# Line buffers of a Toeplitz stage stored with their 32 channels innermost

## What was changed

Both line buffers change their order in the free axis from (channel, line) to (line, channel), with the 32 channels innermost. The four transposes, the matmuls and the copies address the same elements as before. The transposes' line-buffer side is now contiguous; the matmul's moving operand steps 32 words (128 bytes) from line to line. ScalarE's copies into `xw` keep their order of elements and write with that step; those into `xh` take four channels of a line at a time, read PSUM with a step of 128 words and write runs of four words.

```diff
-        xw = region[1].rearrange("p (s n) -> p s n", s=SB)
-        xh = region[2].rearrange("p (s n) -> p s n", s=SB)
+        xw = region[1].rearrange("p (n s) -> p n s", s=SB)
+        xh = region[2].rearrange("p (n s) -> p n s", s=SB)
...
-                    dst = xh if k // 8 else xw
+                    dst = (xh if k // 8 else xw)[:, :, 4 * (k % 8):4 * (k % 8) + 4]
+                    src = ps[0:E, toep_bank(l, k // 8, k % 8), :]
                     act.wait_ge(toep_done, 16 * l + k + 1)
-                    nc.scalar.activation(dst[:, 4 * (k % 8):4 * (k % 8) + 4, :], ps[0:E, toep_bank(l, k // 8, k % 8), :].rearrange("p (s n) -> p s n", s=4),
-                                         ACT.Copy).then_inc(conv_ready, 1)
+                    if k // 8:
+                        nc.scalar.activation(dst, src.rearrange("p (s n) -> p n s", s=4), ACT.Copy).then_inc(conv_ready, 1)
+                    else:
+                        nc.scalar.activation(dst.rearrange("p n s -> p s n"), src.rearrange("p (s n) -> p s n", s=4), ACT.Copy).then_inc(conv_ready, 1)
...
-                        mm = nc.tensor.matmul(..., bd[:, axis, s, :], src[:, s, :],
+                        mm = nc.tensor.matmul(..., bd[:, axis, s, :], src[:, :, s],
...
-                nc.vector.transpose(xw[:, :, n0:n0 + GB * N].rearrange("p s n -> p n s"),
+                nc.vector.transpose(xw[:, n0:n0 + GB * N, :],
                                     v_ch[:, GB * r:GB * (r + 1), :, :, :].rearrange("p b i c j -> p (b i) (c j)")).then_inc(xw_ready, 1)
...
-                    nc.vector.transpose(xh[:, :, b * N:(b + 1) * N].rearrange("p s n -> p n s"),
+                    nc.vector.transpose(xh[:, b * N:(b + 1) * N, :],
                                         v_ch[:, b, :, :, :].rearrange("p i c j -> p j c i")).then_inc(xh_ready, 1)
...
                 nc.vector.transpose(cw.rearrange("p c (n j) -> p n c j", j=N)[:, n0:n0 + GB * N, :, :],
-                                    xw[:, :, n0:n0 + GB * N].rearrange("p s n -> p n s")).then_inc(cw_ready, 1)
+                                    xw[:, n0:n0 + GB * N, :]).then_inc(cw_ready, 1)
...
                     nc.vector.transpose(chh.rearrange("p c (b i j) -> p b j c i", b=B, j=N)[:, b, :, :, :],
-                                        xh[:, :, b * N:(b + 1) * N].rearrange("p s n -> p n s")).then_inc(ch_ready, 1)
+                                        xh[:, b * N:(b + 1) * N, :]).then_inc(ch_ready, 1)
```

More of the change, by code:

```diff
@@ L753, in toeplitz @@
                     for s in range(4 * k, 4 * k + 4):
-                        mm = nc.tensor.matmul(ps[0:E, toep_bank(l, axis, k), P * (s % 4):P * (s % 4 + 1)], bd[:, axis, s, :], src[:, s, :],
+                        mm = nc.tensor.matmul(ps[0:E, toep_bank(l, axis, k), P * (s % 4):P * (s % 4 + 1)], bd[:, axis, s, :], src[:, :, s],
                                               start=True, stop=True)
```

## What the kernel has to compute

```python
xn = srms(x)
u = silu(xn @ Wu + bu)                      # 192 channels
v = silu(xn @ Wv + bv)                      # 192 channels
a_h = tno_coeffs(16, ...)                   # from small MLPs of the position
a_w = tno_coeffs(16, ...)
out = tno_apply(v, a_h, axis=-3) + tno_apply(v, a_w, axis=-2)   # Toeplitz products along H and along W
return (u * out) @ Wo + bo + x
```

## Where the time went without the edit

| | us |
|---|---|
| median of 3 runs (lowest, highest) | 216.71 (215.92, 217.2) |
| the profiled execution: span | 215.1 |
| TensorE passes, busy | 184.8 (86%) |
| VectorE, busy | 159.7 (74%) |
| ScalarE, busy | 130.2 (61%) |
| GpSimd, busy | 76.2 (35%) |

### One profiled run, no edit

One profiled execution on the slowest core, in us unless ns is written; L12 is line 12 of the kernel. 1 busy time (PEld: TensorE's weight loads), 2 busy tenths in 40 slices (PEclk: granted clock), 3 DMA queues, 4 the chain that ended last, 5 costly groups with the idle time before them and its releaser, 6 DMA issues.

```text
span 215.1 us, 3614 instructions
## 1 busy us (share of the span) xinstructions
PE 184.8 (86%) x1341; PEld 155.3 (72%) x1341; DVE 159.7 (74%) x347; ACT 130.2 (61%) x269; POOL 76.2 (35%) x86
## 2 busy tenths in 40 slices
PE   7688969959999598899898999978499978959994
PEld 6445449759998497899883677833199977858994
DVE  2779995999999999436887732889960999944334
ACT  3499996846382899666925556199648640046431
POOL 1578591026392890000016602650000449331100
PEclk9999997979999789999999999999959999985999
DMA  6999500000000000000000000000000000000012
GB/s 158 289 362 452 191 0 0 3 0 0 3 0 0 5 2 3 0 0 3 2 0 0 3 0 0 0 2 3 0 0 0 3 0 0 3 0 0 0 62 88
DMA packets 5445, 8.80 MB, mean 41 GB/s; under 512 B 2412, under 2 KB 4652, under 8 KB 5300
## 3 DMA queue, kind: packets, MB, share of 16 engines
q1 hardware_dynamic: 5428, 8.57, 12.1%
HBM read 7.78 MB, written 0.79 MB: 40 GB/s over the span
## 4 chain that ended last, share of the span: by engine, by line
DVE 43%; PE 36%; ACT 7%; issue 5%; POOL 3%; DMA 3%; SPq 1%; DVEq 0%; ACTq 0%
PE ps L754 10%; DVE gtu_arena L1149 7%; DVE gtu_arena L1115 7%; PE ps L802 5%; DVE gtu_arena L1121 5%; PE ps L833 4%; DVE bd_arena L1129 4%; PE ps L843 4%; ACT gtu_arena L543 4%; POOL rstd L375 3%; PE ps L813 3%; DVE gtu_arena L1136 3%; DMA bd_arena<-in_lw 3%; PE ps L822 2%; PE ps L790 2%
## 5 line engine op out<-in xcount | busy, mean ns | idle before, releaser
L375 POOL TENSOR_TENSOR rstd<-var,half_neg 128x4 f32<-128x4 f32 x20 | 20.4, 1022 | 58.2 <-DVE var L1052 32.8
L754 PE MATMUL ps<-gtu_arena,bd_arena 96*96 96x128 f32 x256 | 35.1, 308 | 6.6 <-DVE gtu_arena L1115 4.1
L754 PEld LDWEIGHTS ps<-gtu_arena,bd_arena 96*96 96x96 f32 x256 | 34.4, 191 | 8.4 <-issue 8.4
L775 PE MATMUL ps<-wo_sb,gtu_arena 96*128 96x96 f32 x224 | 27.3, 279 | 2.4 <-DVE gtu_arena L1142 1.2
L775 PEld LDWEIGHTS ps<-wo_sb,gtu_arena 96*128 96x128 f32 x224 | 26.1, 194 | 3.2 <-DVE gtu_arena L1142 1.3
L527 ACT ACTIVATE gtu_arena<-ps 96x512 f32<-96x512 f32 x32 | 18.6, 597 | 14.8 <-PE ps L754 14.8
L397 POOL TENSOR_TENSOR gtu_arena<-gtu_arena,gate 96x1024 f32<-96x1024 f32 x4 | 9.5, 2364 | 40.5 <-DVE gtu_arena L1136 26.3
L719 PE MATMUL ps<-xnT,wuv_sb 96*128 96x512 f32 x48 | 23.0, 600 | 0.6 <-ACT gate L513 0.5
L513 ACT ACTIVATE gate<-ps,const_sb 32x512 f32<-32x512 f32 (+1 forms) x32 | 21.8, 682 | 1.0 <-PE ps L719 0.3
L490 ACT ACTIVATE sq<-xt 128x384 f32<-128x384 f32 x12 | 6.2, 519 | 23.8 <-DVE xt L1179 18.0
L1136 DVE STREAM_TRANSPOSE gtu_arena<-gtu_arena 96x1024 f32<-96x1024 f32 x8 | 15.1, 1938 | 7.2 <-ACT gtu_arena L527 7.1
(11 more groups left out here) (101 smaller groups left out, 350.2 us busy)
## 6 DMA issues: line engine op xcount, KB each, us to landing
spec_arena<-in_w SPq DMA_DIRECT2D x1, 3456.0 KB, 16.4
xt<-in_x SPq DMA_DIRECT2D x4, 192.0 KB, 5.2
out<-xs SPq DMA_DIRECT2D x3, 192.0 KB, 1.9
rows_sb<-in_rows SPq DMA_DIRECT2D x1, 528.0 KB, 8.2
bd_arena<-in_lw SPq DMA_DIRECT2D x1, 512.0 KB, 5.7
ow_sb<-in_ow SPq DMA_DIRECT2D x1, 384.0 KB, 6.9
mrows_sb<-in_mrows SPq DMA_DIRECT2D x1, 320.0 KB, 3.0
wuv_sb<-in_wuv SPq DMA_DIRECT2D x1, 288.0 KB, 6.5
```

Of the source, the lines that this page charges most:

```text
L375: nc.gpsimd.tensor_tensor(rstd[:, ph, tiles(r)], var[:, ph, tiles(r)], half_neg[:, :], ALU.pow).then_inc(rstd_ready, 1)
L754: mm = nc.tensor.matmul(ps[0:E, toep_bank(l, axis, k), P * (s % 4):P * (s % 4 + 1)], bd[:, axis, s, :], src[:, s, :], start=True, stop=True)
L775: mm = nc.tensor.matmul(ps[:, r, t * E:(t + 1) * E], src[:, c, (GT * r + t) * P:(GT * r + t + 1) * P], wo_sb[:, l, c, :], start=((axis == ...
```

## A guess before measuring

Within each Toeplitz stage the bound was taken to pass from VectorE's transposes to TensorE's height-axis passes, then back to VectorE after the second width axis. Sum: 216.7 - 8 + 14 = about 223 us, range 210.5 to 229.

## Measured

Change in run time: +14.0%.

| | before | after |
|---|---|---|
| median of 4 runs (lowest, highest), us | 216.34 (215.92, 217.2) | 246.52 (244.91, 247.09) |
| the profiled execution: span, us | 215.1 | 244.1 |
| mean granted TensorE clock over the span | 0.944 | 0.790 |

The kernel is slower by 13.96%: the ratio is 1.1396, with a 95% interval of 1.134 to 1.1453. The forecast was 223 us with a range up to 229; the direction held, the size did not. In the experiments, two of the four executions of the first kernel and two of the seven of the kernel before, timed beside it, took at least 1.5% longer than the fastest of their kernel; the ratios leave them out, and the first experiment's profile is of one of them.

What follows compares the result with a forecast made beforehand.

Steps and rivals of the forecast that it cites:

- a transpose loses its price for a stride: VectorE's transposes L1115 and L1136 become contiguous on both sides: 0.75 and 0.72 us less in each of 8.
- those with a stride left on their other side: VectorE's transposes L1121 and L1149, claimed to gain little.
- this is worth 8 us: VectorE's transposes: 6.0 us from L1115, and about 2 of L1136's 5.7 us, counted in the second layer only.
- the 6.0 us that the step counted ahead of TensorE's two starts: All eight L1115 transposes on VectorE, which lie before TensorE's start in the Toeplitz stages.
- a strided pass costs TensorE about what it costs VectorE: TensorE's Toeplitz passes: a similar 0.7 ns a column, 93 ns a pass, 6 us per axis, 24 us in four.
- The 139 ns: TensorE's height passes before the change: 64 in 8.88 us, 139 ns for 128 columns.
- only about 14 of 24 us count: TensorE's Toeplitz passes: low-clock passes absorb most of the stride's price, VectorE's work hides another part, leaving 14 us.
- slower copies by ScalarE hide behind slower TensorE passes: ScalarE's copies, 0.60 us for 512 elements before, get slower but stay hidden behind TensorE.

Runs made afterwards that it cites:

- the first experiment: The changed kernel with the Toeplitz products reading 128 contiguous words of another tile; 211.55 us against 217.35 us for the kernel before, ratio 0.9679.

## Afterwards

### Why the prediction had the direction right and the size wrong

The main cause of the measured outcome, 246.52 us against 216.34, is the stride of TensorE's moving operand, and it costs twice: a pass that took 109 ns at the full clock takes 218 ns, and the clock that falls to half while these passes run stays there through the projection behind them. With that stride alone put into the old kernel it took 249.36 us; with that stride alone taken out of the new one, 211.55 us; with the stride kept, but 16 dense passes in each layer (transposes of a constant, 128 x 128) put between the strided products and the projection, 227.62 us.

- **That a transpose loses its price for a stride: right.** The step said that a transpose of 1,024 elements falls from 1.97 or 1.94 us to the 1.22 us of a contiguous product, and that those with a stride left on their other side gain little. They take 1.22 and 1.21 us; the others went from 1.11 to 1.04 and from 1.08 to 1.01 us. The saving is 0.75 us / 1,024 = 0.73 ns an element. The Trainium skill, in "Vector Engine (DVE) Microarchitecture Reference" under "Measured stream behaviour on trn2", states that a VectorE port keeps its full rate only on runs of at least two adjacent words, with 1.73 against 1.05 ns an element for one source that hops at each element. That difference of 0.68 ns, taken there on another instruction, agrees with the 0.73 ns of these transposes.
- **That this is worth 8 us: in the measured range, if not where the step put it.** With the moving operand contiguous the new layout was 3.2% faster than the old (interval 1.7% to 4.8%), about 7 us, ScalarE's slower copies already paid for. Of the 6.0 us that the step counted ahead of TensorE's two starts, the changed kernel shows 1.3 and 2.8 us, 4.1 in all: in layer 0 ScalarE's work ended last there instead.
- **That a strided pass costs TensorE about what it costs VectorE: nearly right.** The step put 93 ns on a pass of 139 ns, so 232 ns. It went from 109 ns at the full clock to 218 ns, so by 109 ns, and 218 / 128 = 1.70 ns a column. The 139 ns was a mean over two clocks, and the 1.1 ns a column that the step took for VectorE's rate is 0.85 at the full clock and 1.66 at the low one, so the nearness is in part luck. The passes at the low clock did absorb the price, as forecast: a contiguous pass takes 213 ns there, and a strided one 218 ns at either level. The Trainium skill, in "SBUF — State Buffer" under "Specifications (TRN2)", states that an access which crosses to a new 16-byte line pays a penalty. A step of 128 bytes crosses one at every column; the 109 ns added to a pass at the full clock agree with that, but no run here tries a shorter step.
- **That only about 14 of 24 us count, as low-clock passes and VectorE's work take up the rest: the failed step, in two terms.** The Toeplitz stretches grew by 10.2 and 11.0 us, 21 in all, about as much as the busy time of their passes (35.1 to 56.7 us): TensorE became what ends last in them, and VectorE's work hid next to nothing. And the sum had no term at all for what comes after. The projection, untouched by the diff, rose from 27.3 to 47.4 us of busy time at a granted clock of 0.50, and the stretches behind the Toeplitz products grew by 9.6 and 5.0 us, though VectorE's transposes had become shorter. The dense passes ahead of the projection gave back 18.9 us, so this missing term is nearly as large as that of the strided passes.
- **That slower copies by ScalarE hide behind slower TensorE passes: right.** The copies into `xw` went from 0.60 to 1.05 us, those into `xh` stayed at 0.59; ScalarE waited for TensorE all the same. Only with the passes at their old pace did the slower copies enter the chain of waits.

The prediction read the low clock as a discount, since slow passes hide a stride, and did not ask whether the change itself would bring the clock down for the passes behind it. Before, the clock rose again inside each Toeplitz stage and stood at 1.00 when the projection began (54.20 us in layer 0); no row of the kernel before shows it low through a projection.

### What to carry to other kernels

Where a layout must give one engine a stride, price it at every reader, and give it to the one that doesn't set the end: here 0.73 ns an element saved on VectorE was worth some 7 us, while the same step under 128 columns of a float32 product cost 109 ns in each pass that had run at the full clock, 21 us in all. When TensorE's passes get longer for a reason outside the array, look at the granted clock of the stretch behind them too; here it cost nearly as much as the passes did. A short run of dense passes while another engine led brought the clock back at no cost in time.

### What the runs showed of the hardware

- TensorE's records show the strided stretch of layer 0 as 100% busy (11.10 of 11.10 us), and yet the granted clock fell from 1.00 to 0.50 in it. The Trainium skill, in "TensorE: Matmul & The Clock Gate", "Part 1: The HAM clock gate", states that the chip sets this clock by how busy the array has been; here busy in the records was not enough to hold it.
- At the half level TensorE was busy with the projection for 26.3 us without a gap and the clock did not rise, though the same passes ran for 13.5 us at a clock that was already at 1.00 (64.50 to 78.00 us of the run with dense passes). Sixteen transposes of 128 x 128 brought it back within 2.8 us.
- The strided passes are not the only way to the low clock: with the moving operand contiguous it fell in the projection of layer 1, after 6 us in which TensorE was busy for 4.39, and stayed at 0.50 for the next 14 us of that projection.
- ScalarE's copy of 512 elements that steps 32 words at each written element takes 1.05 us; the one that reads PSUM with a step of 128 words and writes runs of four words takes 0.59 us, as long as the contiguous copy (0.60 us).
